# Attention exponentials of four and two PSUM banks in turn, in place of two banks each

**Profile.** The page is one execution under the profiler, slowest core; times in us unless marked ns, Lnnn a source line. Parts: engine busy times, 40 slices in busy tenths (PEclk is TensorE's granted clock), DMA queues, the critical chain, the costliest instruction groups (busy, mean ns, idle before and its releaser), DMA issues. The chain is left out here.

```text
span 4195.6 us, 75015 instructions
## 1 busy us (share of the span) xinstructions
PE 3980.8 (95%) x24512; PEld 1436.5 (34%) x24512; DVE 1240.5 (30%) x3092; ACT 3381.8 (81%) x3899; POOL 158.9 (4%) x172
## 2 busy tenths in 40 slices
PE   6769999999999799999989999999999999999998
PEld 5522222222222277777732222222222222222222
DVE  6742222222222288988820001100010000100001
ACT  5659999999999622322269999999999999999998
POOL 3320000000000000000000000000000000000000
PEclk9889999999999899999999999999999999999999
DMA  6762112121212022222211101111111111101110
GB/s 161 185 145 55 52 49 58 45 59 43 63 40 60 21 73 62 71 57 72 55 48 36 32 24 33 42 32 32 36 32 32 36 32 32 42 25 32 32 32 21
DMA packets 323819, 218.81 MB, mean 52 GB/s; under 512 B 159880, under 2 KB 316432, under 8 KB 323664
## 3 DMA queue, kind: packets, MB, share of 16 engines
q1 hardware_dynamic: 320528, 205.68, 18.9%
q0 software_dynamic: 3136, 11.54, 0.9%
HBM read 140.04 MB, written 77.07 MB: 52 GB/s over the span
## 5 line engine op out<-in xcount | busy, mean ns | idle before, releaser
L894 ACT ACTIVATE prob<-ps 128x1024 f32<-128x1024 f32 (+3 forms) x3328 | 3058.7, 974 | 158.2 <-PE ps L824 127.9
L824 PE MATMUL ps<-q_stack,k_stack 97*128 97x512 bf16 (+3 forms) x6656 | 1655.7, 370 | 46.7 <-DMA q_stack<-minus_shift 45.2
L838 PE MATMUL ps<-prob,v_keys 128*17 128x512 f32 (+2 forms) x13312 | 1673.4, 574 | 23.2 <-DVE prob L911 21.7
L824 PEld LDWEIGHTS ps<-q_stack,k_stack 97*128 97x128 bf16 x6656 | 511.9, 98 | 1669.1 <-ACT prob L894 1220.5
L955 DVE COPY o_sb<-ps 128x512 f32<-128x512 f32 x128 | 88.5, 691 | 1742.7 <-PE ps L838 1742.7
L838 PEld LDWEIGHTS ps<-prob,v_keys 128*17 128x17 f32 x13312 | 220.8, 95 | 691.4 <-ACT prob L894 498.5
L911 DVE TENSOR_TENSOR prob<-prob,mask 128x256 f32<-128x256 f32 x512 | 208.6, 428 | 567.6 <-ACT prob L894 555.1
L1378 DVE SCALAR_TENSOR_TENSOR x<-ps,comb,x 128x256 f32<-128x256 f32 x464 | 223.4, 482 | 29.5 <-PE ps L94 8.9
L94 PE MATMUL ps<-we_high,x1t_high 128*128 128x512 f32 x512 | 212.1, 414 | 9.8 <-DVE x L1378 8.4
L94 PE MATMUL ps<-we_low,x1t_high 128*128 128x512 f32 x512 | 205.3, 401 | 0.0
L1235 ACT ACTIVATE x1t_high<-ps 128x512 fp32r<-128x512 f32 x32 | 17.4, 594 | 218.6 <-PE ps L1122 218.6
(11 more groups left out here) (125 smaller groups left out, 2102.9 us busy)
## 6 DMA issues: line engine op xcount, KB each, us to landing
k_stack<-k_parts SPq DMA_DIRECT2D x768, 64.0 KB, 2.2
q_parts<-part SPq DMA_DIRECT2D x192, 128.0 KB
k_parts<-part SPq DMA_DIRECT2D x192, 128.0 KB
q_stack<-q_parts SPq DMA_DIRECT2D x128, 192.0 KB
v_ones<-v SPq DMA_DIRECT2D x128, 136.0 KB, 4.7
v_keys<-v_ones SPq DMA_DIRECT2D x128, 136.0 KB, 2.4
q_stack<-q_parts SPq DMA_DIRECT2D x128, 128.0 KB
xt_raw<-in_xt SPq DMA_DIRECT2D x16, 512.0 KB, 5.0
```

Source lines behind the costliest of these rows:

```text
L824: last = nc.tensor.matmul(ps[:, bank, w0:QT], kst[:, j, kb * P:(kb + 1) * P], qst[:, j, t * QT + w0:(t + 1) * QT], start=True, stop=True)
L838: last = nc.tensor.matmul(ps[32 * j:32 * j + VW, 6 + t % 2, w0:QT], vt[:, kb, j, :], prob[:, (2 * n + j // 2) % NPR, j % 2, w0:QT], start= ...
L894: nc.scalar.activation(prob[:, u % NPR, :, w0:QT], ps[:, sc:sc + 2, w0:QT], ACT.Exp, scale=SCALE).then_inc(probs_ready, 1)
```

**Old kernel.**

| what | value |
|---|---|
| median of 3 runs | 4203.15 us (4202.99 to 4204.18) |
| span of the profiled execution, first to last instruction | 4195.6 us |
| PE (TensorE matmul) busy | 3980.8 us, 95% |
| ACT (ScalarE) busy | 3381.8 us, 81% |
| DVE (VectorE) busy | 1240.5 us, 30% |
| exponentials, L894 | 3058.7 us in 3328, mean 974 ns |
| score matmuls, L824 | 1655.7 us in 6656 |
| value matmuls, L838 | 1673.4 us in 13312 records, two for each fp32 matmul |
| granted TensorE clock, mean | 0.979 of full speed |

**Task.**

```python
scores = jnp.einsum('bhqk,bhsk->bhqs', q, k) * scale      # layer 1: causal mask
attn = jax.nn.softmax(scores, axis=-1)
attn_out = jnp.einsum('bhqs,bhsk->bhqk', attn, v)
```

**Patch.** Halves are put together into groups that alternate: an even group takes two halves (four banks, one exponential), an odd one takes one half (two banks). The wide groups have banks 0 to 3, the narrow ones banks 4 and 5. A group is wide only where its two halves have the same live columns, and a round must have an even number of groups, so one wide group is split in two where it is needed. The scores of group i are issued in TensorE's program behind the wait for the exponential of group i - 2, which had the same banks, and the values of a quad follow as soon as the group that holds its second half is through. `prob` becomes a ring of three wide and three narrow places, nine halves.

```diff
-NSC = 3
-NPR = 8
+BANKS = (0, 4)
+RING = 3
+def prior(i, n, ring):
+    return i - ring if i >= ring else max(v for v in range(n) if v % ring == i % ring) - n
+def wide_narrow(quads, off):
+    units = [(n, half) for n in range(len(quads)) for half in range(2)]
+    groups, u = [], 0
+    while u < len(units):
+        same = u + 1 < len(units) and off(*quads[units[u][0]]) == off(*quads[units[u + 1][0]])
+        take = 2 if len(groups) % 2 == 0 and same else 1
+        groups.append(units[u:u + take])
+        u += take
+    if len(groups) % 2:
+        i = max(i for i, group in enumerate(groups) if len(group) == 2)
+        groups[i:i + 1] = [[unit] for unit in groups[i]]
+    return groups
...
+    groups = wide_narrow(quads, off)
+    NI = len(groups)
+    group_of = {unit: i for i, group in enumerate(groups) for unit in group}
+    finished = [[n for n in range(NQ) if group_of[n, 1] == i] for i in range(NI)]
+    needed = [max(n for n, _ in group) for group in groups]
+    def slot(n, half):
+        i = group_of[n, half]
+        return i // 2 % RING * 3 + 2 * (i % 2) + groups[i].index((n, half))
...
-        prob = sb("prob", [P, NPR, 2, QT], F32)
+        prob = sb("prob", [P, 3 * RING, 2, QT], F32)
...
-                def scores(r, u):
-                    pe.wait_ge(probs_ready, at(r, NH, before(u, NH, NSC)))
-                    for j in (2 * half, 2 * half + 1):
-                        bank = 2 * (u % NSC) + j % 2
+                def scores(r, i):
+                    pe.wait_ge(probs_ready, at(r, NI, prior(i, NI, 2) + 1))
+                    for m, (n, half) in enumerate(groups[i]):
...
+                        bank = BANKS[i % 2] + 2 * m
+                        for j in range(2):
+                            last = nc.tensor.matmul(ps[:, bank + j, w0:QT], kst[:, 2 * half + j, kb * P:(kb + 1) * P],
+                                                    qst[:, 2 * half + j, t * QT + w0:(t + 1) * QT], start=True, stop=True)
                     last.then_inc(scores_ready, 1)
...
-                    pe.wait_ge(probs_ready, at(r, NH, 2 * n + 2))
+                    pe.wait_ge(probs_ready, at(r, NI, group_of[n, 1] + 1))
...
                 def round_of(r, final):
-                    for n in range(NQ):
-
-                        ahead(r, 2 * n + NSC, final)
-                        if n + 1 < NQ:
-                            ahead(r, 2 * n + NSC + 1, final)
-                        values(r, n)
-                        t, kb = quads[n]
-                        if t and kb == 1:
-                            turn(r, t - 1)
-
-                    ahead(r, NH + NSC - 1, final)
+                    for i in range(NI):
+                        if i + 2 < NI:
+                            scores(r, i + 2)
+                        elif not final:
+                            scores(r + 1, i + 2 - NI)
+                        for n in finished[i]:
+                            values(r, n)
+                            t, kb = quads[n]
+                            if t and kb == 1:
+                                turn(r, t - 1)
                     turn(r, NT - 1)
...
-                        act.wait_ge(pv_done, at(r, NQ, (before(u, NH, NPR) + 1) // 2))
-                        act.wait_ge(scores_ready, at(r, NH, u + 1))
-                        sc = 2 * (u % NSC)
-                        nc.scalar.activation(prob[:, u % NPR, :, w0:QT], ps[:, sc:sc + 2, w0:QT],
+                        before_me = prior(i, NI, 2 * RING)
+                        act.wait_ge(pv_done, at(r, NQ, needed[before_me % NI] + 1 + (before_me // NI) * NQ))
+                        act.wait_ge(scores_ready, at(r, NI, i + 1))
+                        to, bank = slot(*group[0]), BANKS[i % 2]
+                        src = ps[:, bank:bank + 2 * len(group), w0:QT].rearrange("p (m e) q -> p m e q", e=2)
+                        nc.scalar.activation(prob[:, to:to + len(group), :, w0:QT], src,
                                              ACT.Exp, scale=SCALE).then_inc(probs_ready, 1)
```

More of the change, by code:

```diff
@@ L686, in attend @@
     NQ = len(quads)
-    NH = 2 * NQ
     last_quad = [max(n for n, (t, _) in enumerate(quads) if t == u) for u in range(NT)]
@@ L805, in _ @@
             def _(pe):
-                pe.sem_inc(scores_ready, NH)
+                pe.sem_inc(scores_ready, NI)
                 pe.sem_inc(pv_done, NQ)
@@ L809, in _ @@
                 pe.wait_ge(ones_set, 1)
-                def scores(r, u):
-                    n, half = u // 2, u % 2
-                    t, kb = quads[n]
[L815 to L819, removed]
-                    pe.wait_ge(probs_ready, at(r, NH, before(u, NH, NSC)))
-                    for j in (2 * half, 2 * half + 1):
-                        bank = 2 * (u % NSC) + j % 2
-                        last = nc.tensor.matmul(ps[:, bank, w0:QT], kst[:, j, kb * P:(kb + 1) * P],
-                                                qst[:, j, t * QT + w0:(t + 1) * QT], start=True, stop=True)
+                def scores(r, i):
+                    pe.wait_ge(probs_ready, at(r, NI, prior(i, NI, 2) + 1))
+                    for m, (n, half) in enumerate(groups[i]):
+                        t, kb = quads[n]
+                        w0 = off(t, kb)
+                        if kb == 0 and half == 0:
+                            pe.wait_ge(q_loaded[t], at(r, 16 * NQD, 16 * NQD))
+                        if t == (kb // SUB if causal else 0) and kb % SUB == 0 and half == 0:
+                            pe.wait_ge(kv_loaded[kb // SUB], at(r, 16 * NKD, 16 * NKD))
+                        bank = BANKS[i % 2] + 2 * m
+                        for j in range(2):
+                            last = nc.tensor.matmul(ps[:, bank + j, w0:QT], kst[:, 2 * half + j, kb * P:(kb + 1) * P],
+                                                    qst[:, 2 * half + j, t * QT + w0:(t + 1) * QT], start=True, stop=True)
                     last.then_inc(scores_ready, 1)
@@ L838, in values @@
                         last = nc.tensor.matmul(ps[32 * j:32 * j + VW, 6 + t % 2, w0:QT], vt[:, kb, j, :],
-                                                prob[:, (2 * n + j // 2) % NPR, j % 2, w0:QT],
+                                                prob[:, slot(n, j // 2), j % 2, w0:QT],
                                                 start=kb == 0, stop=n == last_quad[t])
@@ L849, in turn @@
                     last.then_inc(o_turned, 1)
[L851 to L856, removed]
-                def round_of(r, final):
-                    for n in range(NQ):
-                        ahead(r, 2 * n + NSC, final)
-                        if n + 1 < NQ:
-                            ahead(r, 2 * n + NSC + 1, final)
-                        values(r, n)
-                        t, kb = quads[n]
-                        if t and kb == 1:
-                            turn(r, t - 1)
-                    ahead(r, NH + NSC - 1, final)
+                def round_of(r, final):
+                    for i in range(NI):
[5 more added lines that the diff above has]
+                            values(r, n)
+                            t, kb = quads[n]
+                            if t and kb == 1:
+                                turn(r, t - 1)
                     turn(r, NT - 1)
-                for u in range(NSC):
-                    scores(0, u)
+                for i in range(2):
+                    scores(0, i)
                 with rounds(k, mybir.EngineType.PE, R - 1) as r:
@@ L879, in _ @@
             def _(act):
-                act.sem_inc(probs_ready, NH)
+                act.sem_inc(probs_ready, NI)
                 nc.scalar.activation(warm[:, :], k.eps[:, 0:1], ACT.Exp).then_inc(warmed, 1)
@@ L885, in _ @@
                 with rounds(k, mybir.EngineType.Activation, B) as b:
[L886 to L889, removed]
-                        act.wait_ge(pv_done, at(r, NQ, (before(u, NH, NPR) + 1) // 2))
-                        act.wait_ge(scores_ready, at(r, NH, u + 1))
-                        sc = 2 * (u % NSC)
-                        nc.scalar.activation(prob[:, u % NPR, :, w0:QT], ps[:, sc:sc + 2, w0:QT],
+                    for g, i in ((g, i) for g in range(NG) for i in range(NI)):
+                        r, group = b * NG + g, groups[i]
+                        w0 = off(*quads[group[0][0]])
+                        before_me = prior(i, NI, 2 * RING)
[4 more added lines that the diff above has]
+                        nc.scalar.activation(prob[:, to:to + len(group), :, w0:QT], src,
                                              ACT.Exp, scale=SCALE).then_inc(probs_ready, 1)
@@ L907, in mask_diagonal @@
                         for half in range(2):
-                            u = 2 * quads.index((t, kb)) + half
-                            dve.wait_ge(probs_ready, at(r, NH, u + 1))
-                            part = prob[:, u % NPR, :, off(t, kb):off(t, kb) + P]
+                            n = quads.index((t, kb))
```

(2 more changed lines are left out.)

**After the run.** The kernel now needs 9.5% more time.

The changed kernel takes 4601.45 us as the median of 4 runs (4597.43 to 4609.89), against 4203.66 us of the kernel before: a ratio of 1.0949 (95% interval 1.0933 to 1.0964), or 398 us more.

The account below looks back on a forecast made before the run. The prediction took TensorE to bound the attention. Layer two's about 185 us less some 10, plus layer one's 70 and 15, made about 260 us more than 4203.66: 4460 us, range 4370 to 4540.

Parts of the forecast that it names:

- TensorE, not ScalarE, sets the pace: Attention before the change: TensorE bounds it at 1.95 us a quad, with no wait that ScalarE could shorten.
- The saving of 0.11 us in three halves: ScalarE's exponentials: a four-bank one takes about 1.87 us, so merging saves 0.11 us, but TensorE's matmuls stay.
- The loop of three quads in layer two: Layer two: three quads take 6.4 us against 5.85, 0.18 us a quad more, about 185 us over 1024 quads.
- the 10 us that turns were to fold into the idle time: Layer two: some 10 us to come off the about 185, for turns that fall into the new idle time.
- What the loop is made of: Attention: the next wide scores wait for the 1.87 us wide exponential, while TensorE has one narrow pair and one quad's values.
- Layer one, the term that failed most: Layer one: 70 us more for 384 full quads and 15 us more for 256 on the diagonal.
- The other side: Whole kernel: waits fold into TensorE's hidden slack, ScalarE's 0.04 us a half counts nearly whole, about 4090 us; faster 0.12.

**Why the prediction was right in direction and wrong in size.**

The forecast was 260 us more, and 398 were measured. Layer one was put at 85 us and grew by 178; layer two was put at 175 and grew by 216.

The main cause, as the runs show it: with two groups in flight in place of three, TensorE can refill a group's banks only when that group's exponential has ended, and the exponential of four banks makes that wait longer than the work TensorE has to do meanwhile. In layer two the loop through it takes 6.48 us for three quads, against 5.85 before. With only the exponentials of this loop cut to half their columns and the other half left out, layer two took 2055.9 us, 12 more than before the change in place of 216 more, and the kernel 4422 us in place of 4601; with the other wide exponentials cut instead, the kernel took 4609.

Two buffers cost time without a wide exponential too, by another loop. The kernel before with two equal buffers of two banks in place of three took 4432 us against 4203, 229 more. The changed kernel with all its groups narrow took 4455, 23 us more than that, and making every other group wide again gave the remaining 146, to 4601. But these two runs leave two of the six score banks unused, which the changed kernel does not. So 229 us is the price of two narrow buffers and not a share of the 398: counted this way width is worth 146 us, while in layer two alone the cut exponentials brought back 203 of 216.

- *TensorE, not ScalarE, sets the pace.* The prediction read this off the stretch after a turn, where TensorE went on at 0.96 and 0.98 us a block although ScalarE had been idle. It held: merging saved 107.5 us of exponentials (3058.7 to 2951.2) and none of it reached the end, as ScalarE's idle time before them rose from 158.2 to 661.8 us. One reading in this step was off: 0.98 us was taken for ScalarE's exponential back to back, but it is a mean. In layer two of the kernel before the starts lie 0.92 and 1.03 us apart in turn, and at the longer step the exponential before has already ended. The saving of 0.11 us in three halves was too high as well: 2 x 0.98 less 1.87 is 0.09, and by the measured starts it is 0.07 (2 x 0.92 less 1.77). Both make the step stronger, not weaker. The Trainium skill, Perfetto Trace Analysis, Optimizing Scalar/DVE Operations, says that larger operations can raise throughput if the engine is saturated, and that breaking them up may help where it isn't and makes other engines stall. This case agrees with the second half: the time that the score matmuls stood waiting for exponentials went from 0.3 to 262.4 us with the larger ones, and was 36.1 us with all groups of the changed kernel narrow.

- *The loop of three quads in layer two.* The prediction added up scores, wide exponential, scores, values, narrow scores and values to 6.4 us, against 5.85 before; the timeline shows 6.48. The sum was right term by term within hundredths of a microsecond: 1.08 from the start of the wide scores to ScalarE's start (1.06 was taken), 1.88 for the exponential (1.87), 0.97 and 0.98 for scores and values (0.96 and 0.98), 0.54 for the narrow pair (0.5), and 0.05 from the exponential's end to the next scores (0.05). Over 1024 quads these hundredths are some 30 us, and of the 10 us that turns were to fold into the idle time nothing shows in the total: layer two grew by 216 us where 175 was forecast. That the loop runs through every second wide exponential only was shown directly: halving those in layer two took 179 us off the kernel, halving the others none.

- *What the loop is made of.* The prediction named the length of the wide exponential and said nothing of the third buffer. That step was incomplete. With two narrow buffers, where no exponential is longer than 1.02 us, TensorE's order (scores, values, scores, behind the exponential that frees the bank) already closes a loop of 4.16 us for two quads, 2.08 a quad against 1.95. I had expected the changed kernel with all its groups narrow to come back to 4200 to 4260 us, and it took 4455. How the 0.21 us a quad in layer two divides between the lost buffer and the width has no one answer: by way of the narrow groups it is 0.13 and 0.08, by way of the halved exponentials nearly all of it is the width. What was missing is that each arrangement of two buffers has a loop of its own, through one wide exponential here and two narrow ones there.

- *Layer one, the term that failed most.* The prediction had 85 us: 70 for the full quads and 15 for the diagonal. It was 178, and these 93 us are more than twice what layer two was off by. By the starts of VectorE's output copies, tiles one to three of a round, each with four full quads more, took 13.44, 21.36 and 28.77 us before (medians) and 15.50, 24.30 and 33.02 after. From the first to the last of them that is 1.92 us for a full quad before and 2.19 after, 0.27 us more, or 104 us for 384 quads. That is an upper estimate, as the last tile holds the end of the round; by the first two of the three tiles alone it is 0.22 us and 84 us. The other 74 to 94 us, where 15 was put, lie at the diagonals and at the starts and ends of rounds. The mistake was to take the loop's cost from full quads and a small rest for the others: on the diagonal the values are short, so there is still less of TensorE's work to lay under a wide exponential. TensorE's timeline after the end of a round's first tile shows it:

```profile
459.43 0.41 PE L862 MATMUL ps<-prob,v_keys 128*17 128x128 f32 x8
459.77 0.60 PE L848 MATMUL ps<-q_stack,k_stack 97*128 97x512 bf16 x2
461.52 1.04 PE L848 MATMUL ps<-q_stack,k_stack 97*128 97x512 bf16 x4 [1.14 <-ACT prob L913]
```

  The last values of the tile take 0.34 us until the next start, not 0.98, and TensorE then stands idle 1.14 us, not 0.45. In the trace this wait comes 47 times in layer one, at the starts of the second, third and fourth tiles of the 16 rounds: 54 us in all. With two equal buffers in the kernel before, and nothing wide, layer one was 105 us longer than with three; with the wide exponentials of the changed kernel halved in layer one alone, 74 of the 178 us stayed. Here, too, the two counts do not add up, and the runs do not say which is the larger part.

- *The lower clock.* It was not in the prediction. At the start of a round ScalarE waits for the last values of the round before, because the ring of probabilities starts there with the place used two groups earlier (62 and 86 groups a round, a ring of six groups):

```profile
448.78 3.28 ACT L913 ACTIVATE prob<-ps 128x2048 f32<-128x2048 f32 x3 [2.15 <-PE ps L862]
```

  Such waits for values come 30 times in the two layers, 70.4 us in all, and not in the kernel before. No run took this seam out of the changed kernel, so what it costs there stays open. Behind the stall at the start of a round of layer one the granted clock fell, here from 451.7 us on (busy us of PE, PEld, DVE, ACT, POOL with counts; then PEclk):

```profile
448.70:451.70 3.00, 1.15 (x6) 0.53 (x6) 1.78 (x5) 2.92 (x3) 0.00 (x0) 0.95 0.36 88
451.70:458.50 6.80, 6.39 (x35) 1.50 (x36) 2.64 (x8) 2.10 (x5) 0.00 (x0) 0.52 0.39 98
458.50:470.00 11.50, 9.91 (x67) 2.66 (x65) 2.23 (x5) 9.95 (x8) 0.00 (x0) 1.00 0.14 35
```

  TensorE was busy for 1.15 of 3.0 us, then ran at about half its clock (0.52) for 6.8 us, that is at 1.2 GHz of 2.4. Rounds of layer one without such a fall took 81.4 and 81.1 us, the mean of fifteen was 83.2; by that, an estimate, it is some 28 us. The kernel before had two such falls in this layer, by the same reckoning 4 us, so some 24 of the 178 us are the clock's. The Trainium skill, TensorE: Matmul & The Clock Gate, A second HAM failure mode: psum-queue depth-cycling, tells of a kernel in which short, frequent idle times between groups of matmuls made the clock go up and down. This case does not bear that out: in layer two, with an idle time of 0.45 us in every period, the mean clock was 1.00, and in layer one the clock fell behind a longer stall.

- *The other side.* The prediction gave 4090 us for the case that the waits fold into hidden slack of TensorE. There was no such slack in layer two: before the change TensorE was busy for 2037 of 2043 us there. Every other kernel that was run took longer than the kernel before, 4422 us at the least.

**What to carry to other kernels.**

Before merging two buffers for a wider instruction, count how many groups stay in flight. With two, write out the loop: the exponential that frees the bank, the scores that refill it, and whatever the producing engine does in order between them; the time a period takes is the longer of this loop and the busiest engine. Work the loop out for the shapes at the edges too (here the diagonal), since there is less work there to cover the wait. And widen instructions only on the engine that sets the pace: here that was TensorE, and the wider instructions were ScalarE's.

**What the runs showed of the hardware.**

A wide exponential with a narrow one right behind it takes 2.79 us for both, of which the narrow one's record is 1.02: the narrow one can start 1.77 us after the wide one, though the wide record lasts 1.88. Two narrow ones in a row, here from the kernel before with two buffers, take 1.94 us, so that the second starts 0.92 after the first:

```profile
3510.47 1.94 ACT L894 ACTIVATE prob<-ps 128x1024 f32<-128x1024 f32 x2 [0.27 <-PE ps L824]
```

So by the starts merging saves ScalarE 0.07 us (1.77 against 2 x 0.92), less than the records' 0.16 (1.88 against 2 x 1.02), while TensorE, which waits for the end, sees the 1.88.

In the attention of layer one the granted clock of TensorE fell 13 times in the kernel after, here behind 1.85 us of idle time in 3 us. In that of layer two (2322 to 4580 us, mean granted clock 1.00) the idle times of 0.45 us in every period left it up. It fell there twice, for 3.4 us each (0.50 from 3031.9 to 3035.3), behind 1.18 us of idle time in 2.9 us at the start of a round; at the start of the round before, 1.23 us of idle time in 2.9 us left it at 1.00.
